# Two thirds of the phase-2 weight turns moved from ahead of the first unit into chunk 0

**Trace summary.** The page is one execution under the profiler, slowest core; times in us unless marked ns, Lnnn a source line. Parts: engine busy times, 40 slices in busy tenths (PEclk is TensorE's granted clock), DMA queues, the critical chain, the costliest instruction groups (busy, mean ns, idle before and its releaser), DMA issues. The chain is left out here.

```text
span 1160.4 us, 20843 instructions
## 1 busy us (share of the span) xinstructions
PE 1049.5 (90%) x6287; PEld 812.6 (70%) x6287; DVE 855.7 (74%) x1808; ACT 584.9 (50%) x1047; POOL 612.9 (53%) x547
## 2 busy tenths in 40 slices
PE   3899999999998599999999999999799999993766
PEld 3677777777777587877878787878678888870333
DVE  4566766767666667777677777778689999985996
ACT  2343344344342456655565656655455555642665
POOL 3540550451330256565656556556479899985541
PEclk9799999999999799999999999999899999995555
DMA  5520000000000153222222223122000000000000
GB/s 140 141 59 8 14 16 7 14 15 7 16 5 1 38 161 112 69 87 72 81 66 99 71 84 100 54 91 74 9 1 1 1 0 0 0 1 1 19 27 27
DMA packets 72420, 51.87 MB, mean 45 GB/s; under 512 B 38404, under 2 KB 57094, under 8 KB 72374
## 3 DMA queue, kind: packets, MB, share of 16 engines
q1 hardware_dynamic: 71110, 50.45, 15.1%
q10 hardware_dynamic: 1264, 0.85, 0.3%
HBM read 49.04 MB, written 2.24 MB: 44 GB/s over the span
## 5 line engine op out<-in xcount | busy, mean ns | idle before, releaser
L1025 POOL TENSOR_TENSOR act<-act,WB 128x512 f32<-128x512 f32 (+1 forms) x176 | 227.0, 1292 | 185.6 <-ACT act L987 185.5
L1059 DVE TENSOR_TENSOR HL<-bank,HH 128x512 fp32r<-128x512 f32 x192 | 132.5, 690 | 104.1 <-ACT HH L992 100.5
L992 ACT CAST HH<-bank 128x512 fp32r<-128x512 f32 x192 | 112.7, 587 | 117.2 <-DVE bank L1055 107.4
L636 POOL TENSOR_TENSOR QB<-QH,one 128x512 bf16<-128x512 f32 x64 | 65.0, 1041 | 190.5 <-ACT QH L594 190.3
L987 ACT ACTIVATE act<-bank 128x512 f32<-128x512 f32 x192 | 115.5, 602 | 52.4 <-PE bank L926 46.3
L1055 DVE TENSOR_TENSOR bank<-bank,act 128x512 f32<-128x512 f32 x192 | 132.5, 690 | 8.1 <-POOL act L1025 6.3
L1396 ACT ACTIVATE HH<-bank 128x512 fp32r<-128x512 f32 x128 | 76.8, 600 | 81.5 <-PE bank L1349 80.4
L1212 POOL TENSOR_TENSOR masked<-same,chl 128x512 fp32r<-128x512 f32 x64 | 84.1, 1315 | 17.2 <-DVE same L1203 17.2
L1446 DVE SCALAR_TENSOR_TENSOR HL<-bank,HH 128x512 fp32r<-128x512 f32 x128 | 83.3, 678 | 2.9 <-ACT HH L1396 2.6
L1427 POOL TENSOR_TENSOR acc<-acc,part 128x512 f32<-128x512 f32 x56 | 78.6, 1404 | 7.4 <-DVE part L1454 7.4
L537 PE MATMUL bank<-st_v,PT 128*64 128x130 f32 x1024 | 75.3, 286 | 6.4 <-DVE On L694 4.8
(11 more groups left out here) (246 smaller groups left out, 2658.5 us busy)
## 6 DMA issues: line engine op xcount, KB each, us to landing
WB<-wmem SPq DMA_DIRECT2D x64, 256.0 KB, 3.2
WB<-wmem SPq DMA_DIRECT2D x32, 170.0 KB
X<-in_x SPq DMA_DIRECT2D x4, 512.0 KB, 10.4
st_t<-in_ctx SPq DMA_DIRECT2D x16, 128.0 KB, 2.8
st_v<-in_ctx SPq DMA_DIRECT2D x64, 32.0 KB, 2.1
nat<-in_L_ffn_W SPq DMA_DIRECT2D x4, 512.0 KB
nat<-in_itok_BxS2xS SPq DMA_DIRECT2D x16, 128.0 KB, 3.5
nat<-in_ctx SPq DMA_DIRECT2D x16, 128.0 KB, 7.6
```

Source lines behind the costliest of these rows:

```text
L992: act.copy(HH[0:m, v % HD, :], U2.bank(v)[0:m, :]).then_inc(s_hi, 1)
L1025: pool.tensor_tensor(act1[0:m, v % HD, :], act1[0:m, v % HD, :], WB[0:m, s % SLOTS, :], ALU.mult).then_inc(s_gated, 1)
L1059: dve.tensor_tensor(HL[0:m, v % HD, :], U2.bank(v)[0:m, :], raw(HH[0:m, v % HD, :]), ALU.subtract).then_inc(U2.free, 1)
```

**Timings so far.**

| | before |
|---|---|
| median of 3 runs | 1162.09 us (1160.78 to 1162.36) |
| profiled execution | 1162.08 us, its span 1160.4 us |
| mean granted TensorE clock | 0.935 of full speed |
| PE busy | 1049.5 us, 90% |
| VectorE busy | 855.7 us, 74% |
| GpSimd busy | 612.9 us, 53% |
| ScalarE busy | 584.9 us, 50% |

**Reference program.**

```python
gate = x @ Wg.T + routing_bias                 # 8 experts, the best 4 are kept
weights = softmax(gate, kept only)
out = swiglu(x, Ws1, Ws2, Ws3)                 # shared expert, no weight
for e in range(8):                             # hidden width 341 each
    h1, h2 = x @ W1[e].T, x @ W2[e].T
    out += weights[:, e] * ((sigmoid(h1) * h1 * h2) @ W3[e].T)
x = x + out                                    # its input was layernorm(x)
```

**Modification.** Six of the 20 items (the router's, units 0 to 3 whole, W1 and W2 of units 4 to 7) are turned ahead of the first unit. The other 14 become a stage `turnL`, one behind the up products of each of units 0 to 13 of chunk 0, through one bank of their own (bank 7). The transposition of the routing weights (`weightsT`) moves behind the up products of unit 1. Waits put each product behind the items that it reads, and the fetches behind the last late item.

```diff
@@ -799,7 +799,9 @@
             U2 = Ring(bank[2:5], sem(st, "u2_full"), sem(st, "u2_free"))
             EO, s_eo = (bank[5], bank[7]), sem(st, "eo_free")
             R = Ring(bank[6:7], sem(st, "r_full2"), sem(st, "r_free2"), sem(st, "r_high2"))
-            K = Ring(bank[0:6], sem(st, "turn_full"), sem(st, "turn_free"), sem(st, "turn_high"))
+            EARLY = 6
+            K = Ring(bank[0:5] + [bank[7]], sem(st, "turn_full"), sem(st, "turn_free"), sem(st, "turn_high"))
+            L = Ring(bank[7:8], sem(st, "turn_full_late"), sem(st, "turn_free_late"), sem(st, "turn_high_late"))
             s_wb = [sem(st, f"wb_landed{k}") for k in range(SLOTS)]
             wmem, s_stored = nc.dram_tensor("wmem", [2, 1 + ER, CW], fp32, kind="Internal"), sem(st, "weights_stored")
             s_begun, s_me, s_xn, s_norm, s_gated, s_hid, s_hi, s_down = (
@@ -834,6 +836,10 @@
                         do(stage, NU + u, c - 1, 1 - q)
                 for v in range(NU):
                     do("up", v, c, q)
+                    if first and v == 1:
+                        do("weightsT", 2, 0, 0)
+                    if first and EARLY + v < len(items):
+                        do("turnL", EARLY + v, c, q)
                     past_unit("split", v - 1)
                     past_unit("gate", v)
                     past_unit("down", v - LAG)
@@ -849,16 +855,13 @@
             def run(eng, do, clear=lambda: None):
                 turns = lambda a, b: [do("turnW", n, 0, 0) for n in range(a, min(b, len(items)))]
                 do("norm", 0, 0, 0)
-                turns(0, 5)
+                turns(0, 4)
                 do("normT", 0, 0, 0)
-                turns(5, 7)
+                turns(4, EARLY)
                 do("weights", 1, 0, 0)
-                turns(7, 10)
                 do("logits", 1, 0, 0)
                 for stage in ("compare", "ties", "ranks", "weigh"):
                     do(stage, 0, 0, 0)
-                do("weightsT", 2, 0, 0)
-                turns(10, len(items))
                 steps(0, 0, True, False, do)
                 clear()
                 with eng.Fori(0, CHUNKS // 2 - 1) as i:
@@ -894,7 +897,7 @@
                                 sp.dma_start(WB[at:at + n, s % SLOTS, :],
                                              wmem[q, e:e + 1, :].to_broadcast([n, CW])).then_inc(s_wb[s % SLOTS], 16)
                             if isinstance(c, int) and c == 0 and s == SLOTS:
-                                K.wait_read(sp, len(items) - 1)
+                                L.wait_read(sp, len(items) - 1 - EARLY)
                             if isinstance(c, int) and c == 0 and s in FETCH:
                                 fetch(FETCH.index(s))
                             if s in CONTEXT:
@@ -917,7 +920,9 @@
                             if v == 0:
                                 R.wait_read(pe, x_item(c))
                                 if isinstance(c, int) and c == 0:
-                                    K.wait_read(pe, len(items) - 1)
+                                    K.wait_read(pe, EARLY - 1)
+                            if isinstance(c, int) and c == 0 and v >= 8 and v % 4 == 0:
+                                L.wait_read(pe, 2 + 3 * (v // 4) - EARLY)
                             for U, hi, lo in ((U1, W1H, W1L), (U2, W2H, W2L)):
                                 U.wait_free(pe, n)
                                 to = U.bank(v)[0:rows(v), :]
@@ -928,6 +933,10 @@
                             U2.wait_read(pe, n)
                             if v == 0:
                                 pe.wait_ge(s_eo, max(c, 1) if isinstance(c, int) else c)
+                            if isinstance(c, int) and c == 0 and v >= 4 and v % 4 == 0:
+                                L.wait_read(pe, 3 + 3 * (v // 4) - EARLY)
+                            if isinstance(c, int) and c == 0 and v == NU - 1:
+                                L.wait_read(pe, len(items) - 1 - EARLY)
                             to, m = EO[q][:, :], rows(v)
                             pe.matmul(to, W3H[0:m, v, :], HH[0:m, v % HD, :], start=v == 0, stop=False)
                             pe.matmul(to, W3L[0:m, v, :], HH[0:m, v % HD, :], start=False, stop=False)
@@ -971,6 +980,14 @@
                             for col, m, src in parts:
                                 ins = pe.transpose(K.bank(v)[0:r, col:col + m], src, ident[0:m, 0:m])
                             ins.then_inc(K.full, 1)
+                        elif stage == "turnL":
+                            parts, r, cols, hi, lo = items[v]
+                            if v == EARLY:
+                                K.wait_read(pe, EARLY - 1)
+                            L.wait_free(pe, v - EARLY)
+                            for col, m, src in parts:
+                                ins = pe.transpose(L.bank(0)[0:r, col:col + m], src, ident[0:m, 0:m])
+                            ins.then_inc(L.full, 1)
                     run(pe, do)
 
                 @block.scalar
@@ -1013,6 +1030,10 @@
                             parts, r, cols, hi, lo = items[v]
                             K.wait_full(act, v)
                             act.copy(hi, K.bank(v)[0:r, 0:cols]).then_inc(K.mid, 1)
+                        elif stage == "turnL":
+                            parts, r, cols, hi, lo = items[v]
+                            L.wait_full(act, v - EARLY)
+                            act.copy(hi, L.bank(0)[0:r, 0:cols]).then_inc(L.mid, 1)
                     run(act, do)
 
                 @block.gpsimd
@@ -1041,6 +1062,7 @@
                     dve.sem_inc(R.free, 1)
                     dve.sem_inc(U2.free, 3)
                     dve.sem_inc(K.free, 6)
+                    dve.sem_inc(L.free, 1)
 
                     def do(stage, v, c, q):
                         n = c * NU + v
@@ -1100,6 +1122,10 @@
                             parts, r, cols, hi, lo = items[v]
                             K.wait_mid(dve, v)
                             dve.tensor_tensor(lo, K.bank(v)[0:r, 0:cols], raw(hi), ALU.subtract).then_inc(K.free, 1)
+                        elif stage == "turnL":
+                            parts, r, cols, hi, lo = items[v]
+                            L.wait_mid(dve, v - EARLY)
+                            dve.tensor_tensor(lo, L.bank(0)[0:r, 0:cols], raw(hi), ALU.subtract).then_inc(L.free, 1)
                     run(dve, do, me.clear)
                     me.wait()
```

**Forecast.** Once chunk 0 runs, TensorE was taken to bound it (busy 4.00 of 4.00 us). The terms were 15.9 - 7.1 - 3.5 - 1 = 4.3 us gained, giving 1157.8 us, range 1153.5 to 1162.0.

**After the run.** New time over old: 1.0084, so slower.

| | before | after |
|---|---|---|
| median | 1162.36 us (1160.78 to 1163.37, 5 runs) | 1172.84 us (1169.38 to 1173.85, 5 runs) |
| span of the profiled execution | 1160.4 us | 1171.1 us |
| mean granted TensorE clock | 0.935 | 0.931 |

The change made the kernel slower: the ratio is 1.0084, with a 95% interval of 1.0069 to 1.0100. About 1158 us was forecast.

What follows compares the result with a forecast made beforehand.

Steps and rivals of the forecast that it cites:

- The first unit starts about 15.9 us sooner: Start of chunk 0: with six items done early, the first unit starts near 390.8 us instead of 406.69 us.
- 14 late turns give back 7.1 us: Chunk 0: late items still cost TensorE their transposes, 0.51 us each, about 7.1 us in a stretch without slack.
- the wait for the first routing weights 3.5 us: Early chunk 0: weights spread until about 401 or 402 us; TensorE's lost time, with their transposition, 3.5 us.
- A pause lowers the granted clock, 1 us: Start of chunk 0: a pause before a burst lowers the granted clock, put at a loss of 1 us.
- Nothing later in the program changes, so the gain reaches the end: After the early stretch: the 4.3 us gained should carry through to the kernel's end, at 1157.8 us.
- strongest rival: Last units of chunk 0: held SyncE fetches make spreads late, GpSimd and TensorE stall, near 1165 us; slower had chance 0.13.
- By bytes the spreads arrive just about when needed, so mostly a small stall: Units 18 to 23 of chunk 0: at 275 GB/s, spreads behind two 1 MB fetches land about in time; small stall.

**Why the prediction was wrong.**

It forecast 1157.8 us and the kernel took 1172.84, because of one step on the SyncE queue. **The main cause:** the late turns moved the release of that queue to unit 13, and behind the release stand 4.99 MB of transfers that take 36.7 us (the stream: from the release at 429.23 us until the last of these units, 23, is weighted at 465.96 us), with the routing weights of units 18 to 23 among them; GpSimd, and TensorE behind it, wait for these. Chunk 0 is 6.70 us ahead at unit 17 and 9.39 us behind at unit 23. Adding only such a hold to the kernel before, with no turn moved, made it 14.7 us slower (1176.10 against 1161.38 us). In the changed kernel with the spreads and the fetches out of the hold, and only the names and contexts left behind it, the time was 1154.17 us, 7.2 us faster than before.

Point by point:

- *The first unit starts about 15.9 us sooner.* Right: 390.56 instead of 406.69 us, 16.1 us.
- *14 late turns give back 7.1 us, the wait for the first routing weights 3.5 us.* Together right within about 1.5 us: 15.9 - 7.1 - 3.5 leaves 5.3 us, and unit 17 came 6.70 us sooner. With the spreads and fetches freed the whole kernel gained 7.2 us. The two terms were not measured apart.
- *A pause lowers the granted clock, 1 us.* That did not happen at the start of the chunk: the pause of 1.56 us before 403.38 us left the clock at 1.00 (2.4 GHz; 402.3 to 404.3 us), and it is 1.00 in the stretch from 412 to 428 us. The term had the wrong sign there: in the kernel before the clock was 0.50 (1.2 GHz) from 396 to 400 us, after TensorE had been busy for 0.18 of the 4 us ahead of it, and in the kernel after, which runs units in both stretches, it is 1.00 in both. Within chunk 0 it fell to 0.50 only with the long waits for units 19 to 23, at 451 to 454 and 464 to 466 us, where it is part of the loss.
- *Nothing later in the program changes, so the gain reaches the end.* Wrong within chunk 0 itself, by the way that the prediction had named as its strongest rival: the spreads behind the held fetches. It gave this rival 1165 us, which was 7.8 us too little.
- *By bytes the spreads arrive just about when needed, so mostly a small stall.* **This is the step that failed.** It named two fetches of 1 MB and the spreads, and took bytes over 275 GB/s, a rate of a stretch in which large transfers fill all DMA engines. Behind the release stand five fetches, four loads of names and contexts, and 14 spreads. Yet bytes alone would still have done little harm: by estimate, 4.99 MB at the 288 GB/s of 431 to 435 us are 17.3 us, so the stream would end near 446.5 us, and unit 23 needs it at about 450 us (456.57 less the 6.70 gained). The stream took 36.7 us. In between there are stretches with 0.06 to 0.07 of the DMA engines busy at 25 to 26 GB/s, about one engine of 16, and among what is sent are spreads of 41, 43 and 83 rows. The trace does not name the transfer that moves in such a stretch, but the sizes fit: the 83 rows of unit 22 are 166 KB, by estimate 6.5 us at 26 GB/s, and units 21 and 22 are weighted 8.4 us apart.

That the row counts make the stream long is shown by a run that kept hold and fetches, and cut each spread into a multiple of 16 rows and a rest: 1155.22 us, 0.53% faster than before, with the same bytes, and the stream took 24.0 us instead of 36.7. The same cut in the kernel before moved nothing (1161.44 against 1161.22 us), since there the same stream started 14.7 us earlier (414.50 instead of 429.23 us), while need came later, and GpSimd never waited on it. The fetches count too: with the five fetches sent ahead of the hold the stream took 25.6 us and the kernel 1159.70 us, with units 22 and 23 still waiting 5.22 and 1.17 us for their spreads. So it takes both, the late release and a stream twice as long as its bytes; taking out the fetches saves some 11 of the 36.7 us, cutting the narrow spreads some 13 us, each with the other left as it was. The names and contexts were not moved by themselves, and why the cut stream still takes 24.0 us and not 17.3 stays open.

The Trainium skill, "DMA: Bandwidth & Descriptors", section "Why a DMA increments its semaphore by 16 and not by 1", states how many engines a transfer gets: the largest number up to 16 that divides the slowest dimension of both sides. By that rule 41, 43 and 83 rows get one engine, and 85 rows five. The trace agrees for one engine, with its 0.07 of the engines busy at 26 GB/s; so does the gain of the cut at multiples of 16. No stretch here shows the five.

**What to carry to other kernels.**

When work is moved later, look for what waits for its end on every queue, also on one that computes nothing: an in-order queue that waits once delays everything behind it, whether it needs the wait or not. Here only the loads of names and contexts needed it, and the fetches and spreads stood behind it all the same. Before a transfer's time is taken as bytes over the best rate of the profile, check its shape: a number of rows with no large factor up to 16 can keep one DMA engine busy and leave the others idle, which a stretch shows as a DMA share near 0.06. A stream that has slack in one order of the work says nothing of its own length; that shows only when it starts late.

**What the runs showed of the hardware.**

About one DMA engine alone (a share of 0.06 to 0.07) moved 25 to 26 GB/s here, against 288 GB/s with nearly all of them busy (0.97). A narrow spread also holds the issuing queue: in the kernel before, the spreads of unit 22 (83 and 45 rows) occupied SyncE's queue for 3.90 us at 435.85 us, 3.63 us of them the second one, while the DMA engines were 0.08 busy (436 to 440 us). In the kernel before with each spread cut at a multiple of 16 rows, the same rows in four transfers took 1.44 us at 436.04 us. In the kernel after, behind a backlog, the two took 6.01 us at 448.28 us. What makes the second one wait was not looked into.
